# Transposing attention probabilities with 32x32 block transposes and a trip through DRAM, and crossed scores in fp32

## The chip, the cores and the metric

The kernel runs on the eight cores of one Trainium2 chip. Each core has its own TensorE (PE), VectorE (DVE), ScalarE (ACT), GpSimd (POOL) and SyncE (SP), and works on its own four of the 32 sequences; the cores exchange nothing. The metric is the device time in microseconds of the slowest core.

## The reference, cut to what matters

One decoder layer over 32 sequences of 256 tokens, model width 256, all in fp32:

```
x = x + self_attention(layernorm(x))                     # 16 heads of 64, rotary, no mask
x = x + cross_attention(layernorm(x), context, mask)     # 16 heads of 64, Wout, bout
x = x + experts(layernorm(x))                            # softmax gate, best 2 of 8, width 256
attention: out = softmax(q k^T / 8) v                    # 256 x 256 probabilities a head
cross:     scores - (1 - mask[query]) * 1e6
```

So one core computes 4 x 32 = 128 heads. For each it needs the probabilities with the queries on the partitions (the softmax runs along the keys) and then with the keys on the partitions (the product with v contracts over the keys). In between they are transposed.

## The kernel before, in words

**Tiles.** 256 tokens are two tiles of 128 partitions. A head's scores, 128 x (2 x 256), fill one PSUM bank. Banks: two for scores (`score_ps`), two for turned probabilities (`pT_ps`), two for units (`unit_ps`), one for the heads' outputs (`oT_ps`), one for the output projection (`wo_ps`).

**Precision.** Most products are made of three reduced-precision (fp32r) products: low x high, high x low, high x high, from operands split in two parts (`pieces`). Self-attention's scores (L809, `q_sb`, `k_sb`) and all value products (L843) are plain fp32; TensorE records each of these as two instructions. Crossed scores use the three products of `q_hi`, `q_lo`, `k_hi`, `k_lo`; ScalarE writes the high part from PSUM (`crossed_high`, L955, L958), VectorE the low one (`crossed_low`, L1153, L1158).

**The order.** Each engine's queue is written out by hand. A batch (one sequence) has 36 slots. Slots 0 to 15 open the 16 self heads, 16 to 19 are a drain in which the residual and the second layer norm are made, 20 to 35 open the 16 crossed heads (`head_in`). Every engine walks through `body(b)` slot by slot. What a slot holds beside its head is the table `UNITS` (Q, K, V projections of a group of four heads, L1 to L3 transposed layer norms, LG, GT, BI and EX for gate and experts) and the table `AT`. A unit marked LATE is read out of PSUM by ScalarE and VectorE one slot later. The experts of one batch run in the slots of the next one, and the opening (b = -1, b = 0) also splits all weights into high and low parts.

For a head opened in slot s:

- slot s, even: TensorE makes the scores of two heads (`scores`), heads s and s + 1, in the two row halves of its array. VectorE takes both row maxima (`row_maximum`: L1130 for self; L1140 for crossed heads, two passes a head, which also adds the mask and writes `probs`). ScalarE exponentiates (L989) into `probs`, four buffers, and sums the rows.
- slot s + 1: VectorE inverts the sums (L1123), GpSimd multiplies (L1434, `probs_ready`).
- slot s + 2: TensorE transposes the four 128 x 128 blocks into `pT_ps` (`turn_probs`, L825), ScalarE copies them to `pT`, two buffers (`pT_out`, L977).
- slot s + 4: TensorE multiplies the values of the pair (`values`, L843). After four heads ScalarE and VectorE write `oT_hi` (L998) and `oT_lo` (L1313), and one slot later TensorE makes the output projection (`project`, L869).

Rotary: VectorE multiplies the projected group by sine and cosine and shuffles the partitions (L1170, L1171, L1175), GpSimd adds (L1422). SP issues all DMAs, in its own order: weights, x, context, mask, biases, and the stores. Its waits inside a batch are those before bout (slot 17), be (18), the store (20), the mask (14, L595) and x (22, L599), and, in the first batch, those before a weight's landing place is used again (`load_piece`, L547).

Of the kernel before, what the change touches and what calls it, by code (L numbers as in the profile page):

```python
# [17 lines left out]
H, HD = 16, 64  # L18
# [16 lines left out]
P_BUFS = 4  # L35
GATE_STEPS = 8
# [19 lines left out]
def meets_values(s):  # L56

    if s % SLOTS == AT["last values"][0]:
        return head_in(s - 3)
    if s % 2 or s % SLOTS == AT["last values"][0] + 1:  # L60
        return None
    return head_in(s - 4)


def projects(s):

    if s % SLOTS == AT["last projection"][0]:
        return head_in(s - 4)
    pair = meets_values(s - 1)
    return pair if pair and pair[1] % HG == 2 else None  # L70
# [57 lines left out]
def order_of(kind, g):  # L128
# [18 lines left out]
    "statistics 3": 4,  # L147
    "norm 3": 5,
# [11 lines left out]
    "residual 3": 3,  # L160
    "projection first": [7, 14, 15, 31],
}

# [12 lines left out]
def layer(nc, x_d, ctx_d, mask_d, sq_d, sk_d, sv_d, so_d, cq_d, ckv_d, co_d, bout_d, wg_d, we_d,  # L176
          be_d, cos_d, sin_d, iota_d, out_d):
    ctx = ExitStack()
    with ctx:
# [47 lines left out]
        with nc.sbuf_tensor("q_sb", [P, 2, NC, T], F32) as q_sb, nc.sbuf_tensor("k_sb", [P, 2, NC, T], F32) as k_sb:  # L227
            pass
        q_hi, k_hi = (sb(name, [P, 2, NC, T], F32R) for name in ("q_hi", "k_hi"))
        q_lo, k_lo = (sb(name, [P, 2, NC, T], F32R) for name in ("q_lo", "k_lo"))  # L230
        v_sb = sb("v_sb", [P, 2, NT, GW])
        probs = sb("probs", [P, P_BUFS, NT, T])
        pT = sb("pT", [P, 2, NT, T])
# [27 lines left out]
        def bank(name):  # L261
# [23 lines left out]
                "summed", "variance", "rstd", "norm", "turned", "hi", "lo", "expert", "added"))  # L285
        x_loaded = Signal("x_loaded", 1, 16)
# [8 lines left out]
        probs_turned = Signal("probs_turned", NH)  # L295
# [14 lines left out]
        pT_ready = Signal("pT_ready", NH)  # L310
        q_hi_ready = Signal("q_hi_ready", NG)
        k_hi_ready = Signal("k_hi_ready", NG)
# [9 lines left out]
        q_lo_ready = Signal("q_lo_ready", NG)  # L322
        k_lo_ready = Signal("k_lo_ready", NG)
# [4 lines left out]
        def key_ready(b, off, g):  # L328

            if b + off == 0 and g == 0:  # L330
                return opening_key, 4
            if g < NG:
                return roped.sem, roped.at(b, off, order_of("K", g) + 1)
            return k_lo_ready.sem, k_lo_ready.at(b, off, g - NG + 1)

        def query_ready(b, off, g):
# [5 lines left out]
            return q_lo_ready.sem, q_lo_ready.at(b, off, g - NG + 1)  # L342
# [59 lines left out]
        def read_signal(kind, g):  # L402
# [3 lines left out]
            return {"V": (v_ready, g + 1), "Q": (q_lo_ready, g - NG + 1), "K": (k_lo_ready, g - NG + 1),  # L406
# [27 lines left out]
        OWN = (slice(0, HD), slice(HD, P))  # L434

# [97 lines left out]

        block = ctx.enter_context(nc.Block())

        @block.sync
        def _(sp):
# [20 lines left out]

            def body(b):
                for s in range(SLOTS):  # L560
                    for j in range(PIECES):
# [49 lines left out]
        def _(pe):  # L611
# [178 lines left out]
            def scores(b, s, h):  # L790
# [10 lines left out]
                if hl == 0:  # L801
                    pe.wait_ge(*query_ready(b, 0, g))
                    pe.wait_ge(*key_ready(b, 0, g))
                products = ((q_sb, k_sb),) if g < NG else pieces(
                    (q_hi, k_hi), (q_lo, k_lo))
                for t in range(NT):
                    for n, (q, k) in enumerate(products):
                        for i, own in enumerate(OWN):
                            last = nc.tensor.matmul(score_ps[(s + i) % 2][:, halves[t]], q[own, g % 2, c, tiles[t]],  # L809
                                                    k[own, g % 2, c, :], start=t == 0 and n == 0,  # L810
                                                    stop=n == len(products) - 1, skip_group_check=True)
                            if t == NT - 1 and n == len(products) - 1:
                                last.then_inc(scored.sem, 1)
# [706 lines left out]
```

## Time and profile before

| | us |
|---|---|
| median of 3 runs | 505.78 |
| lowest and highest | 505.73, 506.24 |
| the profiled execution | 506.0 |
| span of its slowest core | 504.2 |
| spans of its eight cores | 501.7 to 504.2 |

The profile is of one execution, on its slowest core. A busy share is the time in which an engine has an instruction under way. TensorE's instructions overlap, and so do the tails of VectorE's and ScalarE's; the time from one start to the next is what an instruction takes from the queue behind it. The chain that ended last is followed back from the end, at each step to what released it or to the instruction before it on its engine.

### The profile page before, as it was taken

To read this page: it belongs to the slowest core of one execution; us is meant where nothing else is said; L and a number is where in the kernel's file an instruction comes from. 1 tells how busy PE (TensorE), PEld (TensorE's weight loads), DVE (VectorE), ACT (ScalarE), POOL (GpSimd) and SP (SyncE) were. 2 spreads that over 40 slices of the span, in tenths; PEclk is the share of its full clock that TensorE was granted. 3 is DMA by queue.
4 is the path that set the end of the run, shared out by engine and by line. 5 is a ranking of instruction groups with operands and counts; after the bars stand their busy time and mean duration, and the time that the engine had idled before them with its cause. 6 is when DMAs were issued, how large, how long until landed. Compare 5 with 4: busy or idle time off the path is not lost.

```text
span 504.2 us, 10155 instructions; the slowest of 8 cores (501.7 to 504.2 us)
## 1 busy us (share of the span) xinstructions
PE 463.5 (92%) x3550; PEld 380.3 (75%) x3550; DVE 316.7 (63%) x988; ACT 279.6 (55%) x812; POOL 200.7 (40%) x194
## 2 busy tenths in 40 slices
PE   7788876999999999999999999999999999999777
PEld 7766646887777777888787777888787777887565
DVE  3986455777677546666677555767567465654357
ACT  3457763786745652665645652575555652576610
POOL 2775321455656340334547250234646340143300
PEclk9899998899999999999999999999999999999999
DMA  7933230000000000100000000010000000000000
GB/s 173 340 112 119 72 96 1 21 23 1 2 2 0 1 12 6 43 24 0 2 2 1 1 11 1 30 33 10 1 2 1 12 0 2 27 1 2 1 7 21
DMA packets 13842, 15.35 MB, mean 30 GB/s; under 512 B 2016, under 2 KB 11232, under 8 KB 13792
## 3 DMA queue, kind: packets, MB, share of 16 engines
q1 hardware_dynamic: 13792, 14.70, 9.9%
q8 instruction: 29, 0.48, 0.4%
q14 instruction: 21, 0.17, 0.1%
HBM read 13.65 MB, written 1.05 MB: 29 GB/s over the span
## 4 chain that ended last, share of the span: by engine, by line
PE 67%; DVE 16%; ACT 8%; issue 6%; POOL 1%; DMA 1%; POOLq 0%; DVEq 0%; ACTq 0%; SPq 0%
PE unit_ps L648 13%; PE score_ps L809 10%; PE oT_ps L843 10%; PE pT_ps L825 8%; PE wo_ps L869 8%; PE unit_ps L636 8%; PE unit_ps L658 5%; ACT probs L989 4%; DVE probs L1140 3%; DVE oT_lo L1313 2%; DVE swap L1170 2%; DVE neg_max L1130 2%; ACT pT L977 1%; DVE w_lo L1051 1%; PE pT_ps L658 1%
## 5 line engine op out<-in xcount | busy, mean ns | idle before, releaser
L1434 POOL TENSOR_TENSOR probs<-probs,inv_sum 128x512 f32<-128x512 f32 x128 | 132.9, 1040 | 210.3 <-DVE inv_sum L1123 210.3
L825 PE MATMUL pT_ps<-ident,probs 128*128 128x128 f32 x512 | 79.1, 281 | 5.3 <-POOL probs L1434 4.5
L977 ACT ACTIVATE pT<-pT_ps 128x512 f32<-128x512 f32 x128 | 75.7, 595 | 14.7 <-PE pT_ps L825 14.6
L989 ACT ACTIVATE probs<-score_ps,neg_max 128x256 f32<-128x256 f32 x128 | 59.8, 479 | 40.4 <-DVE neg_max L1130 40.4
L989 ACT ACTIVATE probs<-probs,neg_max 128x256 f32<-128x256 f32 x128 | 63.9, 501 | 29.8 <-DVE probs L1140 29.8
L825 PEld LDWEIGHTS pT_ps<-ident,probs 128*128 128x128 f32 x512 | 56.1, 141 | 32.2 <-issue 30.3
L843 PE MATMUL oT_ps<-pT,v_sb 128*64 128x256 f32 x512 | 70.3, 396 | 4.5 <-ACT pT L977 4.5
L1140 DVE TENSOR_SCALAR_CACHE_REDUCE probs<-score_ps,mask_add 128x256 f32<-128x256 f32 x128 | 54.2, 480 | 18.9 <-PE score_ps L809 18.6
L1130 DVE TENSOR_REDUCE neg_max<-score_ps 128x2 f32<-128x512 f32 x64 | 41.0, 682 | 26.5 <-PE score_ps L809 26.1
L648 PE MATMUL unit_ps<-xs_hi,w_lo 128*128 128x256 f32 x176 | 53.8, 305 | 0.0
L843 PEld LDWEIGHTS oT_ps<-pT,v_sb 128*64 128x64 f32 x512 | 31.3, 137 | 28.8 <-issue 10.3
L648 PE MATMUL unit_ps<-xs_hi,w_hi 128*128 128x256 f32 x176 | 50.6, 288 | 0.0
L648 PE MATMUL unit_ps<-xs_lo,w_hi 128*128 128x256 f32 x176 | 50.5, 287 | 0.0
L869 PE MATMUL wo_ps<-w_hi,oT_lo 128*128 128x256 f32 x128 | 38.9, 304 | 10.7 <-DVE oT_lo L1313 9.9
L809 PE MATMUL score_ps<-k_sb,q_sb 64*128 64x256 f32 x256 | 37.2, 409 | 7.7 <-ACT probs L989 5.1
L998 ACT ACTIVATE oT_hi<-oT_ps 128x512 fp32r<-128x512 f32 x32 | 19.2, 600 | 43.1 <-PE oT_ps L843 43.1
L928 ACT ACTIVATE v_sb<-unit_ps 128x512 f32<-128x512 f32 x32 | 19.2, 601 | 42.1 <-PE unit_ps L636 40.1
L1123 DVE RECIPROCAL inv_sum<-row_sum 128x2 f32<-128x2 f32 x128 | 20.0, 159 | 29.3 <-ACT probs L989 29.1
L869 PE MATMUL wo_ps<-w_lo,oT_hi 128*128 128x256 f32 x128 | 36.1, 282 | 0.0
L869 PE MATMUL wo_ps<-w_hi,oT_hi 128*128 128x256 f32 x128 | 36.1, 282 | 0.0
L869 PEld LDWEIGHTS wo_ps<-w_hi,oT_lo 128*128 128x128 f32 x128 | 24.3, 190 | 15.3 <-DVE oT_lo L1313 12.2
L648 PEld LDWEIGHTS unit_ps<-xs_hi,w_lo 128*128 128x128 f32 x176 | 34.5, 196 | 1.1 <-issue 1.0
(199 smaller groups left out, 1128.2 us busy)
## 6 DMA issues: line engine op xcount, KB each, us to landing
landing<-dram_we SPq DMA_DIRECT2D x8, 256.0 KB, 2.8
landing<-dram_ckv SPq DMA_DIRECT2D x7, 256.0 KB, 9.3
landing<-dram_so SPq DMA_DIRECT2D x4, 256.0 KB, 8.0
landing<-dram_cq SPq DMA_DIRECT2D x4, 256.0 KB, 8.3
landing<-dram_co SPq DMA_DIRECT2D x4, 256.0 KB, 3.5
xn<-dram_ctx SPq DMA_DIRECT2D x4, 256.0 KB, 3.0
x_in<-dram_x SPq DMA_DIRECT2D x3, 256.0 KB, 2.7
layer_out<-x SPq DMA_DIRECT2D x3, 256.0 KB, 2.2
```

The lines of the kernel that those rows point to most:

```text
L636: last = nc.tensor.matmul(ps[:, t * GW:(t + 1) * GW], a[:, c, t * P:(t + 1) * P], w[:, m, cols:cols + GW], start=n == 0, stop=n == 3 * NC - 1)
L648: last = nc.tensor.matmul(ps[:, j * T:(j + 1) * T], w[:, m, cols:cols + P], a[:, c, :], start=n == 0, stop=n == 3 * NC - 1)
L658: last = nc.tensor.matmul(ps, a[:, c, t * P:(t + 1) * P], w[:, c, c0:c0 + width], start=i == 0, stop=i == 3 * NC - 1)
L809: last = nc.tensor.matmul(score_ps[(s + i) % 2][:, halves[t]], q[own, g % 2, c, tiles[t]], k[own, g % 2, c, :], start=t == 0 and n == 0, s ...
L825: last = nc.tensor.transpose(pT_ps[s % 2][:, k * T + t * P:k * T + (t + 1) * P], probs[:, hs % P_BUFS, t, k * P:(k + 1) * P], ident[:])
L843: last = nc.tensor.matmul(oT_ps[i * HD:(i + 1) * HD, (hl // 2) * T:(hl // 2 + 1) * T], v_sb[:, g % 2, k, (hl + i) * HD:(hl + i + 1) * HD], ...
L869: last = nc.tensor.matmul(wo_ps[:, t * D:(t + 1) * D], o[:, c, t * P:(t + 1) * P], w[:, m, cols:cols + D], start=gg == 0 and t == 0 and c ...
L977: nc.scalar.activation(flat(pT[:, s % 2, :, :]), pT_ps[s % 2][:], ACT.Copy).then_inc(pT_ready.sem, 1)
L989: last = nc.scalar.activation(dst, src, ACT.Exp, bias=neg_max[:, h % STATS, t:t + 1], scale=1.0 if h < H else -1.0, accum_out=row_sum[:, h ...
L1130: nc.vector.tensor_reduce(neg_max[:, h % STATS, :], ps[:].rearrange("p (t n) -> p t n", t=NT), AX.X, ALU.max, negate=True).then_inc(max_re ...
L1140: last = nc.vector.tensor_scalar(probs[:, s % P_BUFS, t, :], ps[:, t * T:(t + 1) * T], mask_add[:, t:t + 1], None, ALU.subtract, ALU.min, ...
L1434: nc.gpsimd.tensor_tensor(weights, weights, inv.unsqueeze(2).to_broadcast([P, NT, T]), ALU.mult).then_inc(probs_ready.sem, 1)
```

## The change

Probabilities of 26 of the 32 heads of a batch (self heads 0 to 9, all crossed heads; in the last batch 20, since its heads 26 to 31 stay too) are no longer transposed by TensorE. Instead:

- the scores are made with their keys in another order: within each 128 keys, key (i, f) of 32 x 4 goes to column (f, i). The moving operand `k_sb` is read with a step of four elements, 16 bytes; the output is written contiguously.
- VectorE transposes the 32 x 32 blocks of `probs` into `turned` (three buffers), one instruction a head over 128 x 512.
- SP stores `turned` to DRAM, 256 KB in rows of 2 KB, and when that has landed loads it into `pT` (now four buffers), 256 KB in runs of 512 bytes, so that what lay in block row p comes to lie along the free dimension. Four buffers in DRAM.
- the values of such heads are multiplied in slot s + 6 instead of s + 4, from views of `pT` with runs of 32 elements.
- self heads 10 to 15 keep the old way, with the same code.
- crossed scores become fp32 like the self ones: `crossed_low` and the low parts are gone, `q_sb` and `k_sb` hold the crossed groups too.
- V units, residual 3, statistics 3 and norm 3 move to later slots, and other projections stand ahead of their slot's units.

The diff, cut to its core:

```diff
+PT_BUFS = 4
+T_BUFS = 3
+D_BUFS = 4
+def slot_of(h):
+    return h if h < H else h + DRAIN[1] - DRAIN[0]
+def through_dram(b, h):
+    return not 10 <= h < H and not (b == B - 1 and h >= 26)
+def value_slot(b, h):
+    if h == H - 2:
+        return AT["last values"][0]
+    return slot_of(h) + (6 if through_dram(b, h) else 4)
+def projection_slot(b, h):
+    return AT["last projection"][0] if h == H - 2 else value_slot(b, h) + 1
...
-    10: [("V", 3, 0, NOW), ("LG", 0, -1, NOW)],
+    10: [("LG", 0, -1, NOW)],
-    13: [("EX", 1, -1, LATE)],
+    13: [("V", 3, 0, LATE), ("EX", 1, -1, LATE)],
-    27: [("V", 6, 0, LATE), ("L1", 0, 1, NOW)],
+    27: [("L1", 0, 1, NOW)],
-    29: [("K", 0, 1, LATE)],
+    29: [("V", 6, 0, LATE), ("K", 0, 1, LATE)],
-    31: [("V", 7, 0, LATE)],
+    31: [],
-    33: [],
+    33: [("V", 7, 0, LATE)],
...
-    "statistics 3": 4,
-    "norm 3": 5,
+    "statistics 3": 6,
+    "norm 3": 7,
-    "residual 3": 3,
-    "projection first": [7, 14, 15, 31],
+    "residual 3": 5,
+    "projection first": [9, 15, 33],
...
+            def blocks_to_dram(b, h):
+                n = TURNS[b, h]
+                sp.wait_ge(blocks_turned, n + 1)
+                if n >= D_BUFS:
+                    sp.wait_ge(*pT_arrived(*BY_DRAM[n - D_BUFS]))
+                sp.dma_start(scratch[n % D_BUFS], flat(turned[:, n % T_BUFS, :, :])).then_inc(blocks_out[n % T_BUFS], 16)
+            def blocks_to_pT(b, h):
+                n = TURNS[b, h]
+                sp.wait_ge(*out_of_turned(b, h))
+                sp.wait_ge(pv_done.sem, pv_done.at(b, 0, (h - PT_BUFS) // 2 + 1))
+                sp.dma_start(flat(pT[:, pT_place(b, h), :, :]).rearrange("q (p n) -> q p n", p=4),
+                             scratch[n % D_BUFS].rearrange("(p i) (f n) -> (i f) p n", p=4, f=4)) \
+                    .then_inc(pT_in[pT_place(b, h)], 16)
             def body(b):
                 for s in range(SLOTS):
+                    for step, behind in ((blocks_to_dram, 2), (blocks_to_pT, 3)):
+                        if head_in(s - behind):
+                            off, h, _ = head_in(s - behind)
+                            if exists(b, off) and through_dram(b + off, h):
+                                step(b + off, h)
...
-                products = ((q_sb, k_sb),) if g < NG else pieces(
-                    (q_hi, k_hi), (q_lo, k_lo))
+                for t in range(NT):
+                    for i, own in enumerate(OWN):
+                        keys, out = k_sb[own, g % 2, c, :], score_ps[(s + i) % 2][:, halves[t]]
+                        if through_dram(b, h):
+                            keys = keys.rearrange("d (k i f) -> d k f i", k=NT, f=4)
+                            out = out.rearrange("q (k f i) -> q k f i", k=NT, f=4)
+                        last = nc.tensor.matmul(out, q_sb[own, g % 2, c, tiles[t]], keys, start=t == 0, stop=True,
+                                                skip_group_check=True)
...
-                if not exists(b, off):
+                if not exists(b, off) or through_dram(b + off, h):
                     return
...
+                        if through_dram(b, h):
+                            turned_probs = flat(pT[:, pT_place(b, h + i), :, :]) \
+                                .rearrange("q (p t k j) -> q k t p j", p=4, t=NT, k=NT)[:, k]
+                            out = out.rearrange("d (t p j) -> d t p j", t=NT, p=4)
...
+            def turn_blocks(b, s):
+                off, h, hs = head_in(s - 2)
+                if not exists(b, off) or not through_dram(b + off, h):
+                    return
+                n = TURNS[b + off, h]
+                dve.wait_ge(probs_ready.sem, probs_ready.at(b, off, h + 1))
+                if n >= T_BUFS:
+                    dve.wait_ge(*out_of_turned(*BY_DRAM[n - T_BUFS]))
+                nc.vector.transpose(flat(turned[:, n % T_BUFS, :, :]).rearrange("p (f m j) -> p f m j", f=4, j=32),
+                                    flat(probs[:, hs % P_BUFS, :, :]).rearrange("p (m f j) -> p f m j", f=4, j=32)) \
+                    .then_inc(blocks_turned, 1)
...
-            def crossed_low(b, ps, kind, g, off):
...
                     if summed and exists(b, summed[0]):
                         reciprocal(b, *summed[:2])
+                    if head_in(s - 2):
+                        turn_blocks(b, s)
                     if here and s % 2 == 0 and exists(b, 0) and (b, s) != (0, 0):
                         row_maximum(b, s, here[1])
```

`TURNS` numbers the heads of either way in order, `BY_DRAM` lists those that go through DRAM. The row maxima and the exponentials wait for the block transpose (or the old one) of the head four slots back, whose `probs` buffer they write.

## Rows read from the trace of the kernel before

**Rows 1.** The page: busy time, share of the span and instructions of each engine; GB/s in 40 slices.

```profile
PE 463.5 (92%) x3550; PEld 380.3 (75%) x3550; DVE 316.7 (63%) x988; ACT 279.6 (55%) x812; POOL 200.7 (40%) x194
...
GB/s 173 340 112 119 72 96 1 21 23 1 2 2 0 1 12 6 43 24 0 2 2 1 1 11 1 30 33 10 1 2 1 12 0 2 27 1 2 1 7 21
```

**Rows 2.** The chain that ended last, in order of time: start us, us, what.

```profile
204.74 0.98 PE score_ps L809 x12
...
249.36 1.06 PE score_ps L809 x8
250.43 1.01 PE oT_ps L843 x8
251.44 0.59 PE pT_ps L825 x4
...
253.46 1.44 PE unit_ps L636 x12
254.90 0.44 PE pT_ps L825 x4
...
319.26 0.98 PE score_ps L809 x12
...
327.80 0.91 PE score_ps L809 x12
```

**Rows 3.** Busy time of core 7's engines in the self and the crossed stage of one batch.

```profile
core 7: us, PE busy (x) PEld busy (x) DVE busy (x) ACT busy (x) POOL busy (x), PEclk, DMA share, GB/s
...
249.40:319.30 69.90, 68.40 (x500) 54.82 (x500) 42.66 (x123) 34.15 (x102) 26.11 (x25) 1.00 0.02 4
319.30:363.90 44.60, 42.84 (x378) 36.49 (x378) 30.52 (x116) 29.84 (x90) 20.16 (x20) 1.00 0.06 19
```

**Rows 4.** Groups of instructions by line, engine, operation and shape.

```profile
L1434 POOL TENSOR_TENSOR probs<-probs,inv_sum 128x512 f32<-128x512 f32 x128 | 132.9, 1040 | 210.3 <-DVE inv_sum L1123 210.3
L825 PE MATMUL pT_ps<-ident,probs 128*128 128x128 f32 x512 | 79.1, 281 | 5.3 <-POOL probs L1434 4.5 <-ACT pT L977 0.8
L977 ACT ACTIVATE pT<-pT_ps 128x512 f32<-128x512 f32 x128 | 75.7, 595 | 14.7 <-PE pT_ps L825 14.6
...
L1158 DVE TENSOR_TENSOR k_lo<-unit_ps,k_hi 128x512 fp32r<-128x512 f32 x16 | 11.0, 690 | 28.6 <-ACT k_hi L958 28.2
L1153 DVE SCALAR_TENSOR_TENSOR q_lo<-unit_ps,q_hi 128x512 fp32r<-128x512 f32 x16 | 11.0, 689 | 7.4 <-ACT q_hi L955 7.4
```

**Rows 5.** VectorE's instructions in order of time: start us, us, engine, line, operation.

```profile
243.40 0.69 DVE L1170 TENSOR_TENSOR swap<-unit_ps,sin_sb 128x512 f32<-128x512 f32 x1 [0.75 <-PE unit_ps L648]
244.01 0.68 DVE L1171 TENSOR_TENSOR rope<-unit_ps,cos_sb 128x512 f32<-128x512 f32 x1
...
244.63 0.72 DVE L1175 STREAM_SHUFFLE swap<-swap 128x512 f32<-128x512 f32 x1
...
245.25 0.15 DVE L1123 RECIPROCAL inv_sum<-row_sum 128x2 f32<-128x2 f32 x1
245.31 0.47 DVE L1140 TENSOR_SCALAR_CACHE_REDUCE probs<-score_ps,mask_add 128x256 f32<-128x256 f32 x1
...
245.71 0.48 DVE L1140 TENSOR_SCALAR_CACHE_REDUCE probs<-score_ps,mask_add 128x256 f32<-128x256 f32 x1
```

**Rows 6.** DMA issues: out<-in, count, KB each, median us to landing.

```profile
landing<-dram_we SPq DMA_DIRECT2D x8, 256.0 KB, 2.8
...
landing<-dram_cq SPq DMA_DIRECT2D x4, 256.0 KB, 8.3
...
x_in<-dram_x SPq DMA_DIRECT2D x3, 256.0 KB, 2.7
layer_out<-x SPq DMA_DIRECT2D x3, 256.0 KB, 2.2
```

**Rows 7.** Who waited for whom: us in total, times, longest us.

```profile
PEld wo_ps L869 <- DVE oT_lo L1313: 12.2, 14, 1.9
...
PE wo_ps L869 <- DVE oT_lo L1313: 9.9, 16, 1.4
```

More of the change, by code:

```diff
@@ L849, in project @@
             def project(b, s):
[L851 to L854 removed]
+                b, h = PROJECTIONS[b, s]
+                off, g = 0, h // HG
                 if g == 0:
@@ L881, in body @@
                         unit(b, s, 0, *UNITS[s][0][:3])
-                    if meets_values(s) and s != AT["last values"][0]:
-                        values(b, s)
+                    if s != AT["last values"][0]:
+                        for pair in VALUES.get((b, s), ()):
+                            values(*pair)
                     if head_in(s - 2):
                         turn_probs(b, s)
-                    if projects(s) and s in AT["projection first"]:
+                    if (b, s) in PROJECTIONS and s in AT["projection first"]:
                         project(b, s)
@@ L891, in body @@
                         if [s, n] == AT["last values"]:
-                            values(b, s)
-                        if [s, n] == AT["last projection"]:
+                            for pair in VALUES.get((b, s), ()):
+                                values(*pair)
+                        if [s, n] == AT["last projection"] and (b, s) in PROJECTIONS:
                             project(b, s)
-                    if projects(s) and s != AT["last projection"][0] and s not in AT["projection first"]:
+                    if (b, s) in PROJECTIONS and s != AT["last projection"][0] and s not in AT["projection first"]:
                         project(b, s)
@@ L1001, in body @@
                 for s in range(SLOTS):
-                    here, pair = head_in(s), meets_values(s)
-                    group_ends = pair and pair[1] % HG == 2 and exists(b, pair[0])
+                    here, ends = head_in(s), group_ends(b, s)
                     for n, (kind, g, off, late) in enumerate(UNITS.get(s - 1, ())):
@@ L1006, in body @@
                             unit(b, bank_of(b, s - 1, n)[:], kind, g, off)
-                    if group_ends and s != AT["last values"][0]:
+                    if ends and s != AT["last values"][0]:
                         oT_out(b, s)
@@ L1023, in body @@
                             unit(b, bank_of(b, s, n)[:], kind, g, off)
-                        if [s, n] == AT["last values"] and group_ends:
+                        if [s, n] == AT["last values"] and ends:
                             oT_out(b, s)
@@ L1326, in body @@
                             unit(b, bank_of(b, s - 1, n)[:], kind, g, off)
-                    pair = meets_values(s)
-                    group_ends = pair and pair[1] % HG == 2 and exists(b, pair[0])
-                    if group_ends and s != AT["last values"][0]:
+                    ends = group_ends(b, s)
+                    if ends and s != AT["last values"][0]:
                         oT_low(b, s)
@@ L1344, in body @@
                             unit(b, bank_of(b, s, n)[:], kind, g, off)
-                        if [s, n] == AT["last values"] and group_ends:
+                        if [s, n] == AT["last values"] and ends:
                             oT_low(b, s)
```

153 lines of the change are left out of this document (73 added, 80 removed).

## The prediction

> **What bounds the kernel now.** I read the page first, for busy shares [rows 1]: TensorE is busy 92% of the span, VectorE 63%, ScalarE 55%. A share is an average, so I cut the span at the score products that open the stages. Two crossed stages open at 204.74 and at 319.26 us [rows 2]: one batch takes 114.5 us. In both of its stages TensorE is busy 96 to 98% of the stretch, at a granted clock of 1.00, and VectorE 61 and 68% [rows 3]. Then the chain of waits, for what follows directly on what: TensorE's own pieces stand end to end, a score pair, a value pair, the turned probabilities, a projection unit [rows 2]. So the middle of the kernel is TensorE's, and an instruction taken off it is worth its spacing, until VectorE is late.
>
> **TensorE, removed.** The four transposes of a head take 0.44 us of the chain, and 0.59 us where they follow the value products [rows 2]: 0.44 each, and 0.15 more for one of each pair. 128 heads have 512 of them [rows 4], which is four a head. The change takes 26 heads in each of three batches and 20 in the last, 98 heads, or 49 pairs. 98 x 0.44 + 49 x 0.15 = 50.5 us.
>
> **TensorE, added.** A crossed pair is 12 reduced-precision products and takes 0.91 us; a self pair, already fp32, takes 1.06 us [rows 2]. 32 crossed pairs become fp32: 32 x 0.15 = 4.8 us more. Net for TensorE: 45.7 us less.
>
> **The keys' order.** In the 49 pairs the moving operand, the keys, is read with a step of four elements. No row of before has such a read. From below it costs nothing, since the number of columns is unchanged. From above I take a doubling of the pair, 1.06 us more, 52 us in all. I take nothing, because the nearest row is the same instruction, and it takes its columns slowly already: eight passes of 256 columns in 1.06 us, where a crossed pair has twelve in 0.91 [rows 2], so a slower read may hide. I keep 52 us for the range. The Trainium skill (Advanced Engine Details and Errata, section SBUF Cachelines) says that a 16-byte line must be hit at least twice to absorb the memory's latency, and that a different line for each access is penalised. Its step here is exactly 16 bytes, so that rule speaks against this change; no row here shows it. By that rule the sum would be rival 1's.
>
> **VectorE.** Removed: 32 subtractions of the crossed low parts, groups of 0.69 us [rows 4], but such instructions overlap: the next one starts 0.61 us after the one before [rows 5]. So 32 x 0.61 = 19.5 us. Added: 98 block transposes of 128x512. Nearest is the shuffle of the same shape, record 0.72 us, next start 0.62 us later [rows 5]. From below: a pass over 256 columns is spaced by 0.40 us and one over 512 by 0.61 [rows 5], so 512 columns alone are twice the difference, 0.4 us. From above twice the shuffle, 1.24 us. I take 0.62 us: 98 x 0.62 = 60.8. VectorE gets 41 us more, about 11 of them in a full batch. Its busy time per batch is now 42.66 + 30.52 = 73.2 us [rows 3]; 84 of some 106 us is 80%. Not the bound on average. Each block transpose waits for GpSimd's multiplication of its head, and behind it in VectorE's queue stand the next pair's row maxima, for which ScalarE and the next scores wait. The reciprocal that releases GpSimd is issued a slot earlier, and GpSimd is 40% busy [rows 1], so I take nothing; uncovered it would be up to the multiplication's 1.04 us a head [rows 4].
>
> **ScalarE.** 98 copies of 0.595 us go [rows 4], 58 us. Its other work is unchanged, a copy of the high part becoming a plain one. It is on the chain mainly in the first batch, so it gets no term of its own: what TensorE would have gained there, ScalarE's relief gives.
>
> **DMAs.** Each head adds two on SP's queue: 256 KB out, in 2 KB rows, and 256 KB in, in 512-byte rows. Nearest rows are a store of 256 KB in 2.2 us and loads of 256 KB in 2.7 and 2.8 us; under the opening's load such a load takes 8.3 [rows 6]. A crossed pair now takes 44.6 / 8 = 5.6 us [rows 3]; at about 4.9 after the change four DMAs carry 1.05 MB in it, 214 GB/s, against 340 GB/s in the opening [rows 1]. I take 2.2 out and 3 in, and up to 4 and 5 for the range. The order on SP is: out of head h+1, then in of head h. A head turned at time T is out at T + 2.9, but its inbound issue stands behind the wait for the odd head's blocks, near T + 3.9. The odd head, turned some 3.8 us after T since its exponential follows the row maximum (an estimate from the order on VectorE), is out at T + 6.0, and its inbound lands at T + 9.1. TensorE wants both two pairs later, after its scores: T + 2 x 4.9 + 1.1 = T + 10.9. Slack 1.8 us, and 2.6 to 3.4 in the longer self pairs, so the transfers are covered while VectorE keeps step. If they are not, TensorE stands at the value products, and all of its later work with it. SP's older waits (mask, the store after the bias, x to x1) stand in slots 14 to 22; no head's transfer is queued behind the first two, and that in slot 22 is only what VectorE does in the same slot. The weights' reloads wait for a split of the slot before. Nothing for these.
>
> **What is late next.** Values come two slots later, and units and projections shift. Before, rotations stood in front of oT_lo on VectorE, and TensorE idled 9.9 us for it, 16 times, its weight loads 12.2 [rows 7]. In the new table no rotation stands ahead of oT_lo where a group ends (slots 0, 4, 8, 12, 14, 28, 32). I credit 8 us. Against it: (a) in slot 8 TensorE has nothing between the values and the projection, so it waits for oT_hi and oT_lo, some 1.4 us, four batches, 6 us. (b) At four places of a batch (slots 2, 6, 10, 30) VectorE has more than TensorE in one pair. At 30: TensorE a score pair 1.06, values 1.01 and a unit 1.44, 3.5 us [rows 2]. VectorE four row-maximum passes of 0.40, two reciprocals of 0.15, two block transposes of 0.62 and two rotations of 1.85 [rows 5], 6.9 us. The lag of 3.4 us exceeds the slack of 1.8 by 1.6 us; in the self pairs, lags of 3 to 4 exceed their slack by 0.3 to 1.3. These lags are summed the same way from the slot's entries. About 1 us at 4 places of 3.5 batches: 14 us. Sum given back: 6 + 14 - 8 = 12 us.
>
> **Sum.** The profiled execution took 506.0 us, 1.8 us around a span of 504.2; the median of the runs is 505.8. 506.0 - 45.7 + 12 = 472.3 us; I forecast 472. If (b) vanishes it is 458; if it doubles, 486.
>
> **Rivals.**
> 1. **The strided keys cost.** The place is the score product of the 49 pairs, the price up to 1.06 us each. TensorE is then the bound again and the 12 us given back vanish: 506.0 - 45.7 + 52 = 512 us, slower than before. It decides from 45.7 / 49 = 0.93 us a pair. Half the price, 26 us, with a third of the give-back, would give about 490. For it: one element in four is used of what lies together. Against it: the fp32 pair takes 0.13 us a pass where the reduced one takes 0.08 [rows 2]. By the two-hits rule of the Trainium skill, named above, this would be the outcome.
> 2. **VectorE becomes the bound.** Were a block transpose 1.24 us, VectorE would have 73.2 + 26 x 1.24 - 4.9 = 100.5 us in a batch, against TensorE's 114.5 - 12.2 = 102.3, and every pair would wait for one of both: about 110 us a batch, 4.5 less than now over 3.5 batches, 490 in all. Against it: the shuffle moves as many elements between partitions and is spaced no wider than a plain product of the same size [rows 5].
> 3. **The round trip is late.** By the order on SP, a pair cannot be shorter than (out + in + 2.8) / 2. With 5.2 us for both that is 4.0, below the crossed pair of 4.9; from a sum of 7 us on it binds. At 4 + 5 us it is 5.9, 1 us more in each of the 29 crossed pairs: 472 + 29 = 501. For it: eight cores do this at once, and 8.3 us was seen. Against it: that was at 340 GB/s and a queue of many loads.
> 4. **TensorE's saving isn't real,** since other work fills the time: then VectorE and ScalarE would have to be waited for today; the idle times against it are in [rows 7].
>
> **Chances.** Forecast, with its own range of 458 to 486: 0.60. Keys costing: 0.18 in full or nearly (slower), 0.04 in part. VectorE bound: 0.08. Late transfers: 0.07. TensorE's saving not real: 0.03, no change. A measurement tells this kernel from no change at about 0.2%. So faster 0.79, same 0.03, slower 0.18. The range reaches over the forecast's own, the half-priced keys and the two cases at 490 and 501, and leaves out the full price: 457 to 502.
>
> **What would show it.** Right: a batch of 106 us between score openings; a score pair of 1.06 us in the chain, self and crossed; block transposes spaced by 0.6 us; VectorE near 80%; transfers landing in 2 to 3.5 us; TensorE waiting in short pieces for pT behind DMA, in slots after 2, 6, 10 and 30. Wrong: score pairs near 2 us (rival 1), block transposes of 1.2 us (rival 2), DMAs of 4 us and more and long TensorE waits for them (rival 3), or a granted clock below 1.00 in the middle, where it is 1.00 now with TensorE 96 to 98% busy [rows 3].

## The result, and the profile after

The changed kernel takes 567.7 us (runs of 566.6 and 568.8), the kernel before 505.9 in the same comparison: ratio 1.122, interval 1.117 to 1.128. Forecast were 472 us, and the range ended at 502. Its profiled execution took 568.8 us, with a span of 567.1. In some runs, here in two more of the changed kernel (574.9 and 578.8 us), the cores of one die showed a lower clock and a longer time; they are left out of all times in this document, which are medians of the others.

The page of the changed kernel, its busy shares and two rows of its slices of the span (TensorE, the granted clock, both in tenths):

```profile
PE 491.3 (87%) x3030; PEld 359.6 (63%) x3030; DVE 361.3 (64%) x1054; ACT 231.8 (41%) x714; POOL 200.6 (35%) x194
...
PE   7867877998897799989897799999898699997977
...
PEclk9886898989997799989999789999899779999899
```

TensorE is busy longer than before although 392 transposes are gone, VectorE's share is 64% where before it was 63% [rows 1], and the clock now drops in the middle of every batch. The batch between the openings of two crossed stages (230.0 and 366.0 us), cut in four. Columns: stretch, its length, busy time of the five engines, granted clock, DMA share, GB/s:

```profile
230.00:244.40 14.40, 14.40 (x89) 10.24 (x88) 10.79 (x43) 7.45 (x25) 4.12 (x4) 1.00 0.34 113
244.40:260.00 15.60, 14.06 (x85) 9.73 (x84) 10.36 (x33) 7.50 (x25) 6.89 (x7) 0.89 0.67 199
260.00:324.00 64.00, 53.02 (x339) 36.19 (x338) 47.83 (x134) 23.64 (x85) 28.29 (x26) 0.97 0.47 137
324.00:366.00 42.00, 41.61 (x255) 32.19 (x256) 20.34 (x63) 14.20 (x39) 7.11 (x7) 0.92 0.11 30
```

136.0 us, where before it was 114.5. The chain of waits of the same kernel, from the opening of that stage (start, us, piece):

```profile
230.03 1.98 PE score_ps L877 x8
...
234.50 1.98 PE score_ps L877 x8
...
246.66 0.69 DVE turned L1201
...
247.37 0.32 SPq L610
...
247.78 3.84 DMA pT<-turned_dram
...
251.75 1.85 PE oT_ps L913 x8
253.61 2.42 PE unit_ps L715 x12
256.03 1.44 PE unit_ps L703 x12
```

Three things differ from [rows 2]. A score pair takes 1.98 us at a clock of 1.00, not 1.06. TensorE stands behind a transfer of 3.84 us. After that idle time a value pair takes 1.85 us and a unit of twelve products 2.42, for 1.01 and 1.44: TensorE runs at 1.2 GHz for a while, then at 2.4 again. The groups and the issues of DMAs that answer to [rows 4] and [rows 6]:

```profile
L877 PE MATMUL score_ps<-k_sb,q_sb 64*128 64x256 f32 x512 | 120.8, 599 | 27.5 <-ACT probs L1057 18.5
...
L1201 DVE STREAM_TRANSPOSE turned<-probs 128x512 f32<-128x512 f32 x98 | 68.6, 700 | 5.4 <-POOL probs L1501 3.3
...
turned_dram<-turned SPq DMA_DIRECT2D x98, 256.0 KB, 2.6
pT<-turned_dram SPq DMA_DIRECT2D x98, 256.0 KB, 3.5
```

### The profile page after: what moved, and what is told of

Its sections match the earlier page's. It is cut to its first block, busy times and chain, and to the rows that moved or that the text cites. A ratio compares the mean times of both kernels' runs of the same rounds, so it can differ in the third digit from the quotient of the medians.

```text
span 567.1 us, 9429 instructions; the slowest of 8 cores (560.5 to 567.1 us)
## 1 busy us (share of the span) xinstructions
PE 491.3 (87%) x3030; PEld 359.6 (63%) x3030; DVE 361.3 (64%) x1054; ACT 231.8 (41%) x714; POOL 200.6 (35%) x194
## 4 chain that ended last, share of the span: by engine, by line
PE 56%; DVE 18%; DMA 9%; issue 7%; ACT 6%; POOL 1%; SPq 1%; POOLq 0%; DVEq 0%; ACTq 0%
PE score_ps L877 13%; PE unit_ps L715 9%; PE wo_ps L936 8%; PE oT_ps L913 7%; PE unit_ps L703 6%; DMA turned_dram<-turned 5%; PE unit_ps L725 5%; DMA pT<-turned_dram 4%; ACT probs L1057 4%; DVE probs L1220 3%; DVE neg_max L1210 2%; PE pT_ps L893 2%; DVE turned L1201 2%; DVE swap L1238 1%; DVE bn L1133 1%
## 5 line engine op out<-in xcount | busy, mean ns | idle before, releaser
L877 PE MATMUL score_ps<-k_sb,q_sb 64*128 64x256 f32 x512 | 120.8, 599 | 27.5 <-ACT probs L1057 18.5
L913 PE MATMUL oT_ps<-pT,v_sb 128*64 128x256 f32 x512 | 76.8, 428 | 14.2 <-issue 7.1
L877 PEld LDWEIGHTS score_ps<-k_sb,q_sb 64*128 64x128 f32 x512 | 50.3, 202 | 61.2 <-issue 26.5
L913 PEld LDWEIGHTS oT_ps<-pT,v_sb 128*64 128x64 f32 x512 | 35.2, 147 | 60.4 <-issue 47.7
L1201 DVE STREAM_TRANSPOSE turned<-probs 128x512 f32<-128x512 f32 x98 | 68.6, 700 | 5.4 <-POOL probs L1501 3.3
L936 PE MATMUL wo_ps<-w_hi,oT_lo 128*128 128x256 f32 x128 | 39.8, 311 | 17.2 <-DVE oT_lo L1379 15.7
L1379 DVE TENSOR_TENSOR oT_lo<-oT_ps,oT_hi 128x512 fp32r<-128x512 f32 x32 | 22.0, 686 | 42.1 <-ACT oT_hi L1066 42.1
L715 PEld LDWEIGHTS unit_ps<-xs_hi,w_lo 128*128 128x128 f32 x176 | 34.6, 197 | 15.7 <-issue 11.2
L936 PEld LDWEIGHTS wo_ps<-w_hi,oT_lo 128*128 128x128 f32 x128 | 26.2, 204 | 22.2 <-issue 11.0
L936 PE MATMUL wo_ps<-w_hi,oT_hi 128*128 128x256 f32 x128 | 38.1, 298 | 0.0
L936 PE MATMUL wo_ps<-w_lo,oT_hi 128*128 128x256 f32 x128 | 38.0, 297 | 0.0
L715 PEld LDWEIGHTS unit_ps<-xs_lo,w_hi 128*128 128x128 f32 x176 | 34.7, 197 | 0.0
```

What stands on the lines that cost most here:

```text
L715: last = nc.tensor.matmul(ps[:, j * T:(j + 1) * T], w[:, m, cols:cols + P], a[:, c, :], start=n == 0, stop=n == 3 * NC - 1)
L877: last = nc.tensor.matmul(out, q_sb[own, g % 2, c, tiles[t]], keys, start=t == 0, stop=True, skip_group_check=True)
L913: last = nc.tensor.matmul(out, v_sb[:, g % 2, k, (hl + i) * HD:(hl + i + 1) * HD], turned_probs, start=k == 0, stop=k == NT - 1, skip_grou ...
L936: last = nc.tensor.matmul(wo_ps[:, t * D:(t + 1) * D], o[:, c, t * P:(t + 1) * P], w[:, m, cols:cols + D], start=gg == 0 and t == 0 and c ...
L1201: nc.vector.transpose(flat(turned[:, n % T_BUFS, :, :]).rearrange("p (f m j) -> p f m j", f=4, j=32), flat(probs[:, hs % P_BUFS, :, :]).re ...
L1379: nc.vector.tensor_tensor(flat(oT_lo[:]), oT_ps[:], flat(oT_hi[:]).bitcast(F32), ALU.subtract).then_inc(oT_ready.sem, 1)
```

## The experiments

All are built from the changed kernel, but for 4. "Left out" is told in the expectations. The kernel before took 505.8 to 506.7 us in their comparisons.

**1. Keys contiguous.** The score products read `k_sb[own, g % 2, c, :]` as it lies.

```
-                            keys = keys.rearrange("d (k i f) -> d k f i", k=NT, f=4)
+                            keys = keys.rearrange("d (k f i) -> d k f i", k=NT, f=4)
```

> The kernel after, but TensorE reads the keys contiguously, in their natural order (so the turned probabilities meet the wrong value rows; every instruction, transfer and wait stays). Strided keys cost 2.03 - 1.06 = 0.97 us a pair, 49 pairs, 48 us: 572 - 48 = 524 us if nothing else moves. If the pairs were shorter than the round trip through DRAM allows, part of it turns into waits for pT and it stays near 540. If the step costs nothing by itself and the long pairs come from something else, such as DMAs beside them, the score pair stays at 2.03 us and the time at 572.

Measured 555.3 us: 12 less than the changed kernel, not 48. Most score pairs on its chain take 1.06 to 1.11 us (up to 2.08 where TensorE is at the lower clock), read in a pattern of the same dimensions, so it is the step that makes them long.

**2. No waits for the transfers.** The value products of the 98 heads read another tile, contiguous, and wait for no transfer.

```
-                for i in range(2):
-                    pe.wait_ge(*pT_arrived(b, h + i))
+                if not through_dram(b, h):
+                    for i in range(2):
+                        pe.wait_ge(*pT_arrived(b, h + i))
```

> The kernel after with strided keys, all block transposes and all transfers, but the value products of the DRAM heads read a constant table instead of pT and don't wait for its arrival. Waiting for the round trip: the chain of the kernel after holds DMA for 9 percent of 567 us, 51 us, so it falls to about 520 or a little less, since the granted clock should come back to 1.00. VectorE's order as the cause: the waits are for row maxima and oT_lo behind the block transposes, DMA waits only stand where these would, and it stays above 550.

Measured 562.4 us: 5 less. This is the case of its "above 550": the waits for the transfers mostly stand where others would.

**3. Both.**

> Both at once: contiguous keys, and no wait for pT. If the two causes are the whole error, this is what I forecast for the change, 460 to 480 us. If VectorE's 41 us of added work binds, it is above 490, and the row maxima and oT_lo stand in the chain.

Measured 545.1 us: 23 less, and still 39 above the kernel before. Contiguous keys are worth 17 of it once nothing waits for the transfers (562.4 to 545.1). With both suspected costs gone the forecast's 472 is not reached, so a third cause is the largest. This kernel is called the stripped one from here.

**4. The stride alone.** In the kernel before, the keys of the 32 self pairs are read with the step of four elements; nothing else changes.

> The kernel before, with one thing changed: the keys of the 16 self heads (32 pairs) are read with a step of four elements, so their scores lie in another order than the values. The step alone as the price: a self pair goes from 1.06 to 2.0 us, 32 x 0.97 = 31 us, 537 us in all. If the step is free and DMA traffic lengthens the pairs in the kernel after, it stays at 506.

Measured 533.2 us (one run): 27 us over 32 pairs is 0.85 us a pair, and the chain of waits shows pairs of 1.98 and 2.03 us, 0.92 to 0.97 more than before. Where TensorE ends nearly every slot, nearly the whole price is paid; in the changed kernel 49 pairs cost 12 us, a quarter of 49 x 0.97 = 47.5, since TensorE waits there anyway.

**5 and 6. VectorE's block transposes, the transfers' traffic.** From the stripped kernel, once with the transpose cut to 32 of its 512 columns (0.20 us each), once with the transfers cut from 256 to 16 KB:

```
+                if n >= T_BUFS:
+                    nc.vector.transpose(turned[:, n % T_BUFS, 0, 0:32], probs[:, hs % P_BUFS, 0, 0:32])...
```

```
-                sp.dma_start(scratch[n % D_BUFS], flat(turned[:, n % T_BUFS, :, :]))...
+                sp.dma_start(scratch[n % D_BUFS][:, 0:32], flat(turned[:, n % T_BUFS, :, :])[:, 0:32])...
```

> The changed kernel with contiguous keys and value products that do not wait for the transfers (545.1 us), and with VectorE's block transposes cut to one 32-column block each, after the first three; all transfers, all waits and the order of every queue stay. Left out: the turned probabilities are not the heads' own. Theory VectorE's load (the late stretches end on VectorE, TensorE idles there, and the clock falls with it): 95 transposes by 0.6 us is 57 us off VectorE, of which what lies in its chain stretches comes off the time and the clock comes back: 470 to 500 us. Rival, the new timetable (values two slots later, V units moved, statistics and norm moved) or the transfers cost it by themselves: stays above 525 us.

> The same kernel (contiguous keys, no waits for the transfers, 545.1 us) with all block transposes whole, and with each transfer cut from 256 KB to 16 KB; number, order and waits of the transfers stay. Left out: most of the turned probabilities are never moved. Theory VectorE's load: the traffic costs nothing here, 540 to 547 us. Rival, contention of 52 MB of traffic with the engines or with the loads of x and the experts: under 530 us.

Measured 525.8 and 542.8 us (541.2 and 544.4). The block transposes cost 19 us, a third of the 57 they take; the traffic of 51 MB at most 4. The second is what the theory of VectorE's load gave. The first is not its 470 to 500: 525.8 lies just inside the rival's "above 525", and something else holds 19 us above before.

**7. Crossed scores in fp32 alone**, no head by DRAM, the timetable of before:

```
-    return not 10 <= h < H and not (b == B - 1 and h >= 26)
+    return False
```

> The changed kernel with no head sent by DRAM and with the timetable of before: what is left of the change is the crossed scores in fp32 (one product for three, no subtraction on VectorE) and a ring of four turned heads instead of two. Nothing is left out. Theory: 32 crossed pairs by 0.15 us more on TensorE is 4.8 us, against 16 subtractions of 0.6 us less on VectorE: 500 to 512 us. Rival, this part carries much of the loss: above 520 us.

Measured 508.6 us (one run), beside 506.1 to 508.8 for before: as reckoned.

**8. The new timetable alone**, all heads turned by TensorE.

> The changed kernel with all heads turned by TensorE and copied by ScalarE, but with its new timetable: values of 26 of 32 heads two slots later, V units 3, 6 and 7, and statistics, norm and residual 3 at their new places, projections in the new order. Keys contiguous; nothing is left out. Theory VectorE's load: the timetable alone costs little, 505 to 520 us. Rival, the timetable carries the loss: above 530 us.

Measured 522.3 us (one run), above what the theory gave: 14 over the run before it, with no block transpose and no transfer. The timetable is the second cost that the forecast missed. Beside run 5, which has the same timetable and the turns of 98 heads off TensorE, it says more: 525.8 is no less than 522.3, so in the new timetable those turns off TensorE bring nothing (run 5 still carries the whole transfers, worth at most 4 us).

**9 and 10. Is the saving there?** The timetable of before, values four slots behind, the turn of 98 heads taken off TensorE; once with tiny block transposes and transfers, once with whole ones.

```
-    return slot_of(h) + (6 if through_dram(b, h) else 4)
+    return slot_of(h) + 4
```

> The timetable of before, with TensorE's turn and ScalarE's copy of the 26 heads taken away and nothing heavy in their place: block transposes of one 32-column block, transfers of 16 KB, contiguous keys, value products four slots behind that do not wait for the transfers. Left out: the turned probabilities of those heads. Asks whether the 46 us taken off TensorE is there to be had. Theory A, the new timetable costs by itself and the saving is real with the old one: 460 to 475 us. Rival B, TensorE then waits in the loop through the two score banks (scores, row maxima behind VectorE's rotations, exponentials, next scores) and gains little whatever the timetable: 490 to 508 us.

> The same with the old timetable, but with whole block transposes on VectorE and whole transfers. Left out: the value products of those heads do not read the turned probabilities. Theory A: above the previous run by the 20 us that the block transposes cost at the new timetable, 480 to 500 us. Rival B: 510 to 530 us. If VectorE's transposes cost nothing with this timetable, the two runs agree within 5 us.

Measured 490.8 (490.6 and 491.1) and 516.6 us. TensorE has 45.7 us less to do, and with nothing heavy put in its place 15 us come out of it. Rival B holds: the rest is lost to waits. Those for oT_lo come to 24.9 us in the first of the two and 34.6 in the second, for 9.9 before [rows 7]. The chain of waits of the first, slots 1 to 9 of a batch:

```profile
249.61 1.16 PE score_ps L876 x8
...
251.35 0.68 DVE neg_max L1216
252.03 0.60 DVE swap L1244
252.63 0.55 DVE rope L1245
...
253.78 0.68 DVE oT_lo L1385
254.50 1.70 PE wo_ps L937 x12
...
259.94 0.69 DVE swap L1244
...
261.78 0.72 DVE norm L1151 x2
262.69 1.17 DVE neg_max L1216 x2
263.86 0.60 DVE swap L1244
264.45 0.55 DVE rope L1245
...
265.60 0.68 DVE oT_lo L1385
266.42 1.66 PE wo_ps L937 x12
```

Two rotations, row maxima and the norm stand in VectorE's queue ahead of oT_lo, and the projection waits for oT_lo. Before, TensorE had enough to do to cover most of this; 12 us lighter in a batch it does not. Where the saving is lost can be read from the starts of the score pairs, beside those of run 7 (from one crossed opening to the next, 203.8 to 318.9 us there and 199.4 to 309.8 here). The pairs opened in slots 22 to 28, 32, 4 and 8 are 0.8 to 1.0 us shorter, nearly all that their turns took; those of slots 30, 0, 2 and 6 are no shorter, and that of slot 34 is 1.5 longer. VectorE makes its rotations in slots 30, 31, 33, 1, 2, 3, 5 and 6: most slots without gain hold one, though two with gain (33 and 5) do too. The second run says that whole block transposes (and transfers) put 26 us on top: each stands in the same queue.

**11 and 12. Is it the score banks?** All 32 heads by DRAM, so that the two banks of the turn are free, then used as third and fourth score banks.

```
-                    back = (0, h + i - 2) if h >= 2 else (-1, NH - 2 + h + i)
+                    back = (0, h + i - 4) if h >= 4 else (-1, NH - 4 + h + i)
```

> As the run before it (old timetable, whole block transposes and transfers, contiguous keys, no waits for the transfers), but with all 32 heads sent that way, so that the two banks of TensorE's turn stand free. Left out as there. Theory A: 22 further heads leave TensorE, 10 us of it, and come to VectorE, 14 us: 475 to 500 us. Rival B: no gain, 510 to 535 us.

> The previous kernel with four score banks in place of two (the free banks of the turn), so that a pair of scores waits for the exponentials of four heads back instead of two. Left out as there. Rival B, the loop through the two score banks holds TensorE: 25 us or more under the run without it. Theory A, or VectorE's queue itself (not the banks) is what TensorE waits for: within 8 us of it.

Measured 512.3 and 510.4 us. Twice the banks bring 2 us: it is not a free bank that TensorE waits for. Its waits for oT_lo are 45.9 us in run 11 and 51.6 in run 12.

**13 and 14. Which part of the timetable?** The stripped kernel with the values back at four slots, and then the V units back as well, so that only residual, statistics and norm 3 stand late.

```
-    "projection first": [9, 15, 33],
+    "projection first": [7, 14, 15, 31],
```

> Contiguous keys, no waits for the transfers, whole block transposes and transfers, the new places of V units 3, 6 and 7 and of residual, statistics and norm 3, but the value products and projections back at four slots behind. Left out: the value products of the 26 heads do not read the turned probabilities. It stands between 545.1 us (all of the timetable new) and 516.6 us (all of it old). If the two slots of lag cost by themselves: 515 to 525 us. If it is the moved units and statistics that cost: 538 to 547 us.

> The same with the V units back as well, so that of the new timetable only residual, statistics and norm 3 stand two slots later. Left out as there. If their collision with the rotations of slots 5 to 7 on VectorE is what costs (the stretch that ends with TensorE at half clock): 535 to 545 us. If they cost nothing alone: 514 to 521 us.

Measured 514.8 and 514.0 us, both like run 10. With the values at four slots, moved units and moved statistics cost nothing; the two slots of lag, with the projections that follow them, cost the whole 30 us between run 13 and the 545.1. One batch of the stripped kernel, then of run 13, in three stretches of slots that answer to each other (columns as above):

```profile
221.70:265.00 43.30, 37.10 (x269) 29.81 (x268) 34.28 (x120) 20.66 (x68) 18.84 (x18) 0.96 0.54 165
265.00:305.00 40.00, 32.64 (x230) 26.05 (x232) 30.73 (x74) 15.31 (x55) 19.38 (x19) 0.87 0.53 158
305.00:347.40 42.40, 38.70 (x244) 30.24 (x240) 20.39 (x64) 15.39 (x44) 8.14 (x8) 0.92 0.12 30
```

```profile
213.60:256.00 42.40, 37.98 (x277) 29.70 (x276) 34.24 (x120) 20.98 (x69) 18.39 (x18) 0.96 0.51 156
256.00:293.00 37.00, 32.30 (x232) 25.22 (x232) 31.79 (x75) 14.86 (x55) 19.80 (x19) 0.95 0.56 168
293.00:329.40 36.40, 34.42 (x230) 27.70 (x230) 19.37 (x63) 15.15 (x44) 8.14 (x8) 1.00 0.18 52
```

VectorE's busy time is the same, 85.4 us in both, and TensorE's instructions are nearly as many. The second stretch is where VectorE is late: it is busy 30.7 of 40 us over all, but without a gap where it counts. The groups of VectorE in 275.7 to 297.7 us of the stripped kernel (busy, mean ns, idle time before):

```profile
L1214 DVE TENSOR_REDUCE neg_max<-score_ps 128x2 f32<-128x512 f32 x8 | 5.0, 665 | 2.7 <-PE score_ps L877 2.7
L1205 DVE STREAM_TRANSPOSE turned<-probs 128x512 f32<-128x512 f32 x7 | 4.9, 697 | 0.0
...
L1152 DVE TENSOR_SCALAR norm<-x,mean_var,rstd 128x256 f32<-128x256 f32 x2 | 2.3, 1184 | 0.2 <-POOL rstd L1476 0.2
```

22 us of rotations, maxima, norm and seven block transposes, in which VectorE waits 0.2 us once its first maximum stands (the 2.7 lie ahead of it). At the end of it TensorE has been idle for 4.04 us, ahead of a projection that then takes 2.90 us for 1.44. By the starts of the score pairs this batch is 9.9 us longer than that of run 13 (125.7 and 115.8), and the two pairs opened in slots 8 and 12 account for all of it: 12.4 and 11.7 us, for 5.1 and 7.3. The chain goes on at the lower clock:

```profile
297.75 2.90 PE wo_ps L938 x12
300.64 2.37 PE unit_ps L703 x12
...
309.95 2.08 PE score_ps L877 x8
312.03 1.90 PE oT_ps L915 x8
```

At 2.4 GHz these four take 1.43, 1.44, 1.06 and 1.01 us, 4.3 less; two more pieces of this stretch add 1.1. So of the 9.9 us some 5 are the clock, and the rest is idle time.

**15. Is it the clock?** Dummy products in those idle times of the stripped kernel.

```
+                    if s == 8 and exists(b, 0):
+                        keep_busy(12)
...
+                if s == 9:
+                    keep_busy(36)
```

> The kernel with contiguous keys, no waits for the transfers and the new timetable (545.1 us), with dummy products of 128 columns put into TensorE's two longest idle times of a batch: 12 ahead of the scores of slot 8 (idle 1.71 us there) and 36 ahead of the projection of slot 9 (idle 4.04 us there). Left out as in that kernel. In its profile the clock is 0.87 in the stretch that ends there and 0.92 in the next, where the kernel with four slots of lag has 0.95 and 1.00 and is 3.0 and 6.0 us shorter. Theory, much of what the lag costs is the clock that falls in those gaps: 4 to 7 us a batch come back, 522 to 535 us. Rival, the clock is only a sign of the gaps, and the lag costs by late work: 541 to 548 us.

Measured 555.3 us, 10 more. The dummies were too long. In the third batch (its chain, core 3):

```profile
300.98 2.68 PE pT_ps L820 x24
...
305.74 8.23 PE pT_ps L820 x72
```

The gaps of the stripped kernel there were 1.71 and 4.04, so some 5 us are too much; in the first batch the 36 took 9.89 us where TensorE had idled 1.47. They held the clock; two stretches of 10 us of this kernel, then three of the stripped one in its late stretch:

```profile
295.00:305.00 10.00, 9.91 (x81) 8.10 (x81) 9.64 (x27) 3.80 (x15) 5.10 (x6) 1.00 0.48 146
305.00:315.00 10.00, 10.00 (x90) 9.54 (x87) 5.96 (x11) 2.54 (x9) 4.80 (x5) 1.00 0.63 198
```

```profile
290.00:300.00 10.00, 4.97 (x26) 3.63 (x27) 8.90 (x23) 3.41 (x13) 6.05 (x6) 0.62 0.49 150
300.00:310.00 10.00, 6.61 (x46) 5.44 (x44) 4.00 (x17) 3.69 (x14) 1.04 (x1) 0.84 0.31 88
310.00:320.00 10.00, 10.00 (x48) 7.42 (x49) 4.82 (x19) 4.62 (x13) 2.81 (x3) 0.68 0.33 97
```

The time of 522 to 535 us did not come, nor did the rival's 541 to 548, since the dummies cost more than they filled. The theory's 4 to 7 us a batch is another matter: from the crossed opening ahead of these slots to the next it is 126.5 us, 0.8 more than in the stripped kernel, with some 5 us of dummies too much, so the clock gave back some 4, if the excess was paid in full, which no run shows by itself. That agrees with the 5 us read from the chain of the stripped kernel. By both readings the clock carries about half of what the lag costs in this batch; the gaps that bring it down carry the rest.

**16. Four heads by DRAM, 16 to 19.** Correct in full; ScalarE writes their keys in the turned order, so TensorE reads them contiguously.

```
+    return 16 <= h < 20
...
+                        place = place.rearrange("d (k f i) -> d k i f", k=2 * NT, f=4)
+                        ps = ps.rearrange("d (k i f) -> d k i f", k=2 * NT, f=4)
```

> Correct in full: only heads 16 to 19 of each batch go by DRAM, where TensorE had no gaps and VectorE some; their keys are written in the turned order by ScalarE when it copies them, so that TensorE reads them contiguously; their values are six slots behind, all else is at its old place, crossed scores in fp32. Taken off TensorE: 16 turns of 0.44 us, 7 us; put on VectorE: 16 transposes of 0.6 us in a stretch where it is 65 to 79% busy. Theory, a turn sent away pays only where TensorE ends the slots: 498 to 505 us. Rival, VectorE's queue holds there too once TensorE is lighter: 506 to 512 us.

Measured 513.8 us, slower than before. TensorE's first row of waits is no longer VectorE's. The row names no releaser, and the kernels without transfers have no such row; the chain of waits, below it, leads to the transfers:

```profile
PE oT_ps L910 <- issue: 10.4, 4, 3.6
```

```profile
212.56 0.73 DVE turned L1202
...
213.31 0.32 SPq L610
...
213.72 4.54 DMA pT<-turned_dram
...
220.44 1.08 PE oT_ps L910 x8
```

The chain names the load of the pair's first head, landed at 218.3. That of the second was issued at 216.3, and with the 4.1 us that such a load takes here (median of this stretch) it lands when the value products start, at 220.4. Here score pairs stand 4 us apart and the load of x shares the queue: the transfers land late.

**17. The same with heads 20 to 23.**

```
-    return 16 <= h < 20
+    return 20 <= h < 24
```

> Correct in full: as the kernel with four heads by DRAM, but with heads 20 to 23 in the place of 16 to 19, so that the two transfers of a head meet slots of 5 to 8 us a pair and no load of x (the other one waited 2 to 3.6 us a batch for its transfers, with score pairs 4 us apart). V unit 7 stands two slots later and head 24's values too, since they wait for group 5. Theory, the four heads' 7 us off TensorE come through once the transfers land in time: 498 to 504 us. Rival, VectorE's queue (row maxima behind block transposes and rotations) or the later values take it back: 505 to 512 us.

Measured 502.4 us (500.2 to 503.0, five runs), ratio to before 0.991, interval 0.987 to 0.994: faster than both kernels, if by less than 1% of the one before. Its waits of TensorE:

```profile
PE wo_ps L933 <- DVE oT_lo L1380: 7.2, 13, 1.4
PE oT_ps L910 <- issue: 5.1, 4, 1.5
...
PE oT_ps L910 <- DMA pT<-turned_dram: 2.4, 3, 1.0
```

The waits for transfers are down from 10.4 us to 7.5, and those for oT_lo have not grown (before, 9.9 [rows 7]). 16 turns of 0.44 us are 7 us off TensorE; against run 7 some 6 came through, 4 against the kernel before.

## Why the prediction was wrong

By the runs, the 62 us between 505.9 and 567.7 are: +2.7 for fp32 (run 7), -17.8 for the turns (run 9, 490.8), +25.8 for block transposes and transfers (run 10), +28.5 for the lag (run 3 against 10), +22.6 for strided keys and waits for transfers. Other orders of the same steps split them otherwise: at the new timetable the block transposes are worth 19, the turns nothing (run 5 beside 8), and the new timetable costs 14 with the turns on TensorE (run 8 against 7), 35 with them off (run 5 against 9). The steps that failed:

- **"An instruction taken off it is worth its spacing, until VectorE is late"**, a term of 45.7 us net. Measured 15. The instructions were counted and priced rightly; the condition was passed over. VectorE was late at once, between slots 30 and 7, where rotations stand ahead of oT_lo and the row maxima; in slots 22 to 28 the saving came through (run 9). The 9.9 us of [rows 7] were the sign: TensorE already waited there, and in run 9 that wait grew to 24.9 us, half of what did not come through. This is nearer to rival 4, which I gave 0.03, than to anything else in the forecast.
- **"Not the bound on average."** The block transpose was 0.61 us apart, as taken; rival 2's price of 1.24 did not come. It was the bound all the same, in stretches: VectorE's average was 66% of a batch (89.3 of 136 us) and the block transposes with their transfers cost 26 us. Dividing busy time by the batch was the wrong test. The lag at single slot pairs was summed, 14 us, but not how lags add up over consecutive pairs with a rotation in each.
- **The later values: 12 us given back** with a credit of 8. Measured 28.5 (30 between runs 3 and 13). Not the moved units, not the statistics, as long as the values stand at four slots. The credit of 8 for shorter waits for oT_lo did not come: they are 15.7 us in the changed kernel and 24.9 in the stripped one, for 9.9 before. Term (a), 1.4 us of waiting for oT_lo after the values of slot 8, was a gap of 4.04 in the stripped kernel, and the clock fell with it; in the batch that was read, the pairs of slots 8 and 12 hold the whole cost of the lag, about half of it the clock. Which item of VectorE's queue has to go from in front of that oT_lo (the norm, the rotations, the maxima) no run separates.
- **The keys' order, taken at nothing.** With all else equal (run 4) the pair is 0.92 to 0.97 us longer, and 0.85 a pair reaches the total; the upper end was 1.06. My reason, that an fp32 pass is slow enough to hide it, was wrong: the pair nearly doubled. The Trainium skill (Advanced Engine Details and Errata, section SBUF Cachelines) asks for two hits in a 16-byte line; by that rule the trace agrees, 1.98 us for 1.06. The same pair read contiguously from the permuted copy is back at 1.06 (run 17). Rival 1 had the price right and its total of 512 wrong, since it made TensorE the bound and VectorE free.
- **The transfers** landed in 2.6 and 3.5 us, for 2.2 and 3 taken and 4 and 5 as the bound. "Covered while VectorE keeps step" failed with VectorE: waits for them were worth 5 us, 10 with contiguous keys (run 3 against 1). Their traffic costs next to nothing.
- **Fp32 for the crossed scores**, 4.8 us on TensorE: measured 2.7, from one run; it also takes work off VectorE.

Among the signs named beforehand, score pairs near 2 us and a clock below 1.00 were the ones that came; the batch was 136 us, not 106, and VectorE's share of it rose from 64 to 66%, not to 80%.

## What to carry to other kernels

Before work is moved from the busiest engine to the second, lay the second one's queue beside it slot by slot and look for runs of consecutive slots in which it has no gap; the share of the span says nothing of them, and a short wait that already exists there can grow to swallow much of what is taken off. Make the move first where the trace shows the receiver idle and the trip covered: four heads out of 32, in slots of 4 to 6 us a pair, gained 4 us where 26 lost 62. And take nothing for a strided operand without measuring it; let the engine that writes the tile permute it.

## What the runs showed that was not expected

A moving operand read with a step of 16 bytes cost fp32 products nearly twice their time: 1.98 against 1.06 us for eight passes of 256 columns, at a granted clock of 1.00. ScalarE's write with that step, in run 16, takes 1.06 us where the plain copies of crossed keys take 0.57 to 0.60; done once for four heads, that is cheap beside eight score products for each pair. And two idle times of 1.71 and 4.04 us within 9 us came with a granted clock of 0.62 in the stretch that holds the second, with the projection behind it at 2.90 us for 1.44: TensorE had fallen to 1.2 GHz. Filling them held 2.4 GHz and gave back some 4 us of that batch, less than the dummies ran over; filled to their length and no more, they might pay, which no run here shows.
